# Lane sums of layers 0 and 1 on VectorE, those of layer 2 on GpSimd

## The chip, the cores and the metric

One core of a Trainium2 chip runs the kernel. The metric is the device time of one execution in microseconds (us). The times given are the median of several executions.

## What is computed

A recommendation tower for 2048 rows. Each row has 39 embeddings of 16 numbers, gathered from 39 tables. Three layers of a compressed interaction network follow, then a small dense network:

```python
e = stack([tbl_f[ids[:, f]] for f in range(39)], axis=1)      # 2048 x 39 x 16
x0 = xk = e
for idx, (W, b) in enumerate(params):                         # 3 layers of 128 maps
    z = relu(einsum('bhd,bkd,hks->bsd', x0, xk, W) + b[None, :, None])
    if idx != 2:
        xk = z[:, :64, :]
        direct.append(z[:, 64:, :])
    else:
        direct.append(z)
logit = sum(concatenate(direct, axis=1), axis=-1)             # over the 16 numbers d
h = relu(concatenate([logit, dense_ctx], 1) @ W_top1 + b_top1)
y = relu(h @ W_top2 + b_top2) @ W_top3
```

What the change touches is the sum over d: 64 maps of layer 0, 64 of layer 1 and 128 of layer 2.

## The kernel before

The 2048 rows are 16 tiles of 128. A tile is handled in four steps (q = 0 to 3), each for four of the 16 numbers d, called lanes; a step's columns are 4 lanes x 128 rows = 512 (`CHUNK`). So there are 64 steps. The steps of tiles 1 to 14 run in hardware loops, one on each engine, whose body is one tile.

A step has 24 items in a fixed order, `ITEMS`, and every engine walks through the same list: ten of layer 1, then seven that mix the rest of layer 2's previous step with four of layer 0 for the next step, then the first seven of layer 2. An item is a product of two tensors (VectorE, lines 577 and 598) which TensorE then contracts with weights into `ps_z0`, `ps_z1` or `ps_z2`. Its kind says how precision is kept. A WHOLE item goes into TensorE as it is. For the kinds V and G, ScalarE rounds the product (`hi`, line 698), and the rest (`lo`, line 333) is a subtraction: by VectorE for V, whose product lies in PSUM (`ps_v`), by GpSimd for G, whose product lies in SBUF (`prod`). GpSimd has nine G items a step.

The operands of the products come by DMA: `x0rep` for layers 1 and 2 (SP's queue, line 389, each load released by the product that last read its buffer), and `x0rot` for layer 0 (ScalarE's queue, line 365, three loads a step, issued behind the rounding of item 3, for item 12 of the same step). GpSimd also issues the gathers of the embeddings (line 469), nine or ten a step, spread between its subtractions.

ScalarE applies relu to the three accumulators. `relu_direct` (line 686) writes 64 partitions for layer 0 or layer 1 into `direct[..., 0, :]`, `relu2` (line 691) all 128 for layer 2 into `direct[..., 1, :]`; `direct` has two buffers by the step's parity. GpSimd's `lane_sums` (lines 473 to 502) adds the four lanes of both halves, in two instructions of 128x512 a step (one in a tile's first step), into `lanesum`. It stands in GpSimd's program before its eighth G item (`SUM_PLACE = 7`, item 20) and handles the step before. In a tile's last step a further add (line 501) makes the tile's logits, which SP writes out (`spill`). ScalarE waits for these sums (`s_sum`) before `relu_direct` of layer 0 overwrites the buffer.

After the last step the dense network runs, for four blocks of 512 rows.

Of the kernel before, what the change touches and what calls it, by code (L numbers as in the profile page):

```python
# [39 lines left out]
BT = B // P  # L40
LANES = 4
Q = D // LANES
CHUNK = LANES * P
# [22 lines left out]
DIRECT0_PLACE = 5  # L66
GATHER_PLACE = 3
SUM_PLACE = 7
QUARTERS = [range(F * i // 4, F * (i + 1) // 4) for i in range(4)]
LAG = 3  # L70
H1 = 512
# [7 lines left out]
ALU = mybir.AluOpType  # L79
# [40 lines left out]
def wait_past(eng, sem, value):  # L120

    if not isinstance(value, int) or value > 0:
        eng.wait_ge(sem, value)
# [54 lines left out]
def dlrm_tower(nc, tables, ids, dense_t, ident, w0a, w0b, w1_whole, w2_whole, w_split, cin_bias, wt1, bt1,  # L178
               wt2, bt2, wt3, x0rows, logits, out):
    with ExitStack() as ctx:  # L180
# [6 lines left out]
        def sem(name):  # L187
            return ctx.enter_context(nc.semaphore(name))
# [23 lines left out]
        direct = sb("direct", [P, 2, 2, CHUNK])  # L212
        lanesum = sb("lanesum", [P, 2, CHUNK // 2])
# [57 lines left out]
        s_direct0 = sem("s_direct0")  # L271
        s_direct1 = sem("s_direct1")
        s_direct2 = sem("s_direct2")
        s_add = sem("s_add")
        s_sum = sem("s_sum")
        s_h1 = sem("s_h1")
        s_h1r = sem("s_h1r")
# [11 lines left out]
        CIN_LOADS = 7  # L289

        ADDS = 2 * Q
        block = ctx.enter_context(nc.Block())

        def pair(parity, j):
# [170 lines left out]
        def _(pool):  # L465
# [7 lines left out]
            def lane_sums(t, q):  # L473

                c, half = Q * t + q, CHUNK // 2
                r = direct[:, q % 2, :, :]
                pool.wait_ge(s_direct0, c + 1)
                pool.wait_ge(s_direct1, c + 1)
                pool.wait_ge(s_direct2, c + 1)
                done = ADDS * t + (2 * q - 1 if q else 0)  # L480
                wait_past(pool, s_add, done)
                if q == 0:
                    pool.tensor_tensor(lanesum[:, :, :], r[:, :, 0:half], r[:, :, half:], ALU.add) \
                        .then_inc(s_add, 1)
                    pool.wait_ge(s_add, done + 1)
                else:
                    pool.tensor_tensor(lanesum[:, :, :], lanesum[:, :, :], r[:, :, 0:half], ALU.add) \
                        .then_inc(s_add, 1)
                    pool.wait_ge(s_add, done + 1)
                    pool.tensor_tensor(lanesum[:, :, :], lanesum[:, :, :], r[:, :, half:], ALU.add) \  # L490
                        .then_inc(s_add, 1)
                    pool.wait_ge(s_add, done + 2)
                pool.sem_inc(s_sum, 1)  # L493
                if q == Q - 1:
                    last = isinstance(t, int) and t == BT - 1
                    if last:

                        pool.wait_ge(s_prod, upto(c, at(c, 2, HEAD2 - 1)))
                    else:
                        wait_past(pool, s_spill, 16 * t)  # L500
                    pool.tensor_tensor(all_logits[:, :, P * t:] if last else logit[:, :, :],
                                       lanesum[:, :, 0:P], lanesum[:, :, P:half], ALU.add).then_inc(s_add, 1)

            def step(t, q, tile=None, i=None):
# [4 lines left out]

                start, summed = GATHER_PLACE if q == 2 else 0, SUM_PLACE  # L510
                fields = list(QUARTERS[i]) if tile is not None else []
# [37 lines left out]
        def _(dve):  # L549
# [32 lines left out]
            def product(c, q, k):  # L582
# [12 lines left out]
                if j == 0:  # L595
# [2 lines left out]
                nc.vector.tensor_tensor(out, pair(parity, j), twice(maps), ALU.mult) \  # L598
                    .then_inc(s_prod, 1)

            def step(t, q, late):

                c = Q * t + q
                items = items_of(c)
                for k, (layer, j, kind) in enumerate(items):

                    waits = items is LAST_ITEMS and (layer, j) == (2, 0)
                    while late and (late[0][3] <= k or waits or kind == V):
                        ago, q1, k1, _ = late.pop(0)
                        make_lo(dve, nc.vector.tensor_tensor, c - ago, q1, k1, s_lov)  # L610
                    product(c, q, k)
                    if kind == V:
                        late.append((0, q, k, k + LAG))
                return [(ago + 1, q1, k1, due - len(items)) for ago, q1, k1, due in late]
# [19 lines left out]
            end = CHUNKS - 1  # L634
            for _, q, k, _ in late:
                make_lo(dve, nc.vector.tensor_tensor, end, q, k, s_lov)


            def subtract(dst, x, x_hi, done):
# [22 lines left out]
        def _(act):  # L662
# [25 lines left out]

            def relu2(c, parity, contracted):
                act.wait_ge(s_used, contracted)  # L690
                nc.scalar.activation(direct[:, parity, 1, :], ps_z2[:, :], ACT.Relu,
                                     bias=cb_sb[:, 2:3]).then_inc(s_direct2, 1)

# [7 lines left out]
            def step(t, q):  # L701
                c = Q * t + q
                items = items_of(c)
                more, first = items is not LAST_ITEMS, items is FIRST_ITEMS
                ahead = more and items_of(c + 1) is not LAST_ITEMS
                head = at(c, 2, 0)
                for k, (layer, j, kind) in enumerate(items):
# [17 lines left out]
                    if k == head + MAPS1_PLACE and more:  # L725
                        relu_maps(ps_z0, 0, 0, maps1, upto(c, at(c, 0, I0 - 1)), s_maps1)
                    if k == head + DIRECT0_PLACE and more:
                        wait_past(act, s_sum, c)
                        relu_direct(ps_z0, 0, HALF, (q + 1) % 2, s_direct0)

            act.wait_ge(s_cin_w, 16 * CIN_LOADS)
# [23 lines left out]
            def mlp(n):  # L755
# [19 lines left out]
                act.wait_ge(s_y, n + 1)  # L775
                if isinstance(n, int) and n == 0:
                    act.wait_ge(s_sum, CHUNKS)
                nc.scalar.activation(y_sb[0:1, bass.ds(NB * n, NB)], ps_z2[0:1, :], ACT.Copy).then_inc(s_yc, 1)

            mlp(0)  # L780
# [226 lines left out]
```

## Time and profile before

| | us |
|---|---|
| median of 3 runs | 2556.0 |
| lowest and highest | 2544.34, 2557.56 |
| profiled execution | 2546.58 |
| its span, first to last instruction | 2544.8 |

| engine | busy in the profiled span | instructions |
|---|---|---|
| TensorE (PE) | 94% | 8296 |
| VectorE (DVE) | 87% | 2071 |
| GpSimd (POOL) | 84% | 1332 |
| ScalarE (ACT) | 55% | 1571 |

Times are from the span's start. PE is the matmuls, PEld the weight loads. A wait for several semaphores is put down to the one that came last. TensorE's granted clock is at full speed (2.4 GHz) in nearly the whole span: mean 0.997.

### The profile page before, as it was taken

The numbers are of one execution on the slowest core, as the hardware profiler recorded it, in microseconds if no ns is written. First come the engines' busy times: TensorE is split into PE (matmuls) and PEld (weight loads), VectorE is DVE, ScalarE is ACT, GpSimd is POOL, SyncE is SP. The second block draws the span as 40 slices with busy tenths as digits, with TensorE's granted clock in tenths as the row PEclk, the third lists the DMA queues.
The fourth block names the chain that finished last, engine by engine and source line by source line (L and its number), as shares of the span: only waits on it lengthen the run. The fifth ranks groups of instructions, "written<-read, shape, count | busy, mean of one in ns | idle before, by whom it ended". The sixth has DMA issues, their size and how long they took to land. (4 is left out here: it accounts for less than half of the span.)

```text
span 2544.8 us, 35455 instructions
## 1 busy us (share of the span) xinstructions
PE 2387.3 (94%) x8296; PEld 1531.2 (60%) x8296; DVE 2219.8 (87%) x2071; ACT 1405.5 (55%) x1571; POOL 2138.9 (84%) x1332
## 2 busy tenths in 40 slices
PE   0699999999999999999999999999999999999999
PEld 0366666656666666666666666666666566666655
DVE  0599998999999999999999989999998999999971
ACT  1265565655555565555656555565655555565554
POOL 6589989889998999899998889889988898976660
PEclk9899999999999999999999999999999999999999
DMA  2787778877777877787788778777878877877730
GB/s 64 192 198 199 203 185 188 199 184 196 196 199 179 203 200 187 189 199 203 189 196 198 186 181 202 198 189 199 197 186 181 193 189 188 195 199 192 192 109 0
DMA packets 168370, 466.08 MB, mean 183 GB/s; under 512 B 55160, under 2 KB 69624, under 8 KB 160637
## 3 DMA queue, kind: packets, MB, share of 16 engines
q1 hardware_dynamic: 133670, 348.37, 51.4%
q10 hardware_dynamic: 14632, 111.63, 20.3%
q0 software_dynamic: 19968, 5.15, 2.4%
q14 instruction: 87, 0.71, 0.1%
q8 instruction: 13, 0.21, 0.0%
HBM read 455.13 MB, written 9.84 MB: 183 GB/s over the span
## 5 line engine op out<-in xcount | busy, mean ns | idle before, releaser
L333 POOL TENSOR_TENSOR lo<-prod,hi 128x1024 fp32r<-128x1024 f32 x576 | 1380.8, 2399 | 198.4 <-ACT hi L698 163.9
L598 DVE TENSOR_TENSOR prod<-x0rep,maps 128x1024 f32<-128x1024 f32 x896 | 1065.1, 1215 | 46.6 <-DMA x0rep<-x0rows 41.0
L801 PE MATMUL ps_z<-prod,w_sb 128*128 128x512 f32 (+1 forms) x2176 | 1013.3, 595 | 13.4 <-DVE prod L578 13.4
L698 ACT ACTIVATE hi<-prod 128x1024 fp32r<-128x1024 f32 x576 | 610.0, 1059 | 564.9 <-DVE prod L598 527.4
L843 PE MATMUL ps_z<-hi,w_lo 128*128 128x512 f32 x1792 | 764.2, 426 | 4.8 <-ACT hi L698 3.4
L817 PE MATMUL ps_z<-lo,w_hi 128*128 128x512 f32 x1792 | 700.2, 472 | 71.1 <-POOL lo L333 66.2
L843 PE MATMUL ps_z<-hi,w_hi 128*128 128x512 f32 x1792 | 708.2, 395 | 0.0
L469 POOL DMA_INDIRECT emb<-tbl,ids_sb x624 | 601.1, 963 | 125.6 <-issue 93.7
L801 PEld LDWEIGHTS ps_z<-prod,w_sb 128*128 128x128 f32 (+1 forms) x2176 | 413.3, 190 | 366.1 <-issue 313.8
L698 ACT ACTIVATE hi<-ps_v 128x1024 fp32r<-128x1024 f32 x384 | 394.3, 1027 | 305.3 <-DVE ps_v L598 282.8
L817 PEld LDWEIGHTS ps_z<-lo,w_hi 128*128 128x128 f32 x1792 | 329.9, 189 | 298.0 <-issue 122.8
L598 DVE TENSOR_TENSOR ps_v<-x0rep,maps 128x1024 f32<-128x1024 f32 x384 | 470.2, 1225 | 29.1 <-ACT maps L681 10.3
L843 PEld LDWEIGHTS ps_z<-hi,w_lo 128*128 128x128 f32 x1792 | 336.9, 188 | 108.1 <-issue 29.4
L843 PEld LDWEIGHTS ps_z<-hi,w_hi 128*128 128x128 f32 x1792 | 337.1, 188 | 102.5 <-issue 30.1
L578 DVE TENSOR_TENSOR prod<-ps_x,x0rot 117x1024 f32<-117x1024 f32 (+1 forms) x256 | 266.8, 1084 | 147.4 <-DMA x0rot<-x0rows 142.8
L333 DVE TENSOR_TENSOR lo<-ps_v,hi 128x1024 fp32r<-128x1024 f32 x256 | 311.9, 1218 | 0.2 <-PE ps_z L817 0.2
L681 ACT ACTIVATE maps<-ps_z,cb_sb 64x512 f32<-64x512 f32 x256 | 166.7, 651 | 93.0 <-PE ps_z L801 86.3
L335 DVE TENSOR_TENSOR lo<-ps_v,hi 128x512 fp32r<-128x512 f32 x128 | 87.6, 685 | 17.9 <-issue 10.7
L793 PE MATMUL ps_x<-ident_sb,emb_rot 128*117 128x128 f32 x256 | 40.4, 281 | 65.3 <-ACT emb_rot L669 60.5
L686 ACT ACTIVATE direct<-ps_z,cb_sb 64x512 f32<-64x512 f32 x128 | 86.7, 677 | 18.3 <-POOLq L493 16.1
L336 DVE TENSOR_TENSOR hi<-ps_v,hi 64x512 fp32r<-64x512 f32 x128 | 88.9, 695 | 1.8
L669 ACT ACTIVATE emb_rot<-emb 128x624 f32<-128x624 f32 x48 | 62.6, 1464 | 41.8 <-DMA emb<-tbl,ids_sb 41.8
(60 smaller groups left out, 629.2 us busy)
## 6 DMA issues: line engine op xcount, KB each, us to landing
x0rep<-x0rows SPq DMA_DIRECT2D x640, 256.0 KB, 4.1
x0rep<-x0rows SPq DMA_DIRECT2D x1280, 128.0 KB, 4.4
x0rot<-x0rows ACTq DMA_DIRECT2D x186, 546.0 KB
emb<-tbl,ids_sb POOLq DMA_INDIRECT x624
x0rows<-x0stack ACTq DMA_DIRECT2D x62, 78.0 KB
x0rows<-x0stack ACTq DMA_DIRECT2D x62, 42.0 KB
x0rep<-w_split SPq DMA_DIRECT2D x1, 1920.0 KB, 8.2
logits<-logit SPq DMA_DIRECT2D x15, 128.0 KB, 6.7
```

The costliest lines, as they stand in the source:

```text
L333: op(low, product, high.bitcast(F32), ALU.subtract).then_inc(done, 1)
L335: op(low[:, 0, :], product[:, 0, :], high[:, 0, :].bitcast(F32), ALU.subtract)
L336: op(high[HALF:, 1, :], product[HALF:, 1, :], high[HALF:, 1, :].bitcast(F32), ALU.subtract) \
L469: pool.indirect_dma_start(emb[:, f, :], None, tables[f][:, :], bass.IndirectOffsetOnAxis(ap=ids_sb[:, f:f + 1], axis=0)).then_inc(s_gather ...
L578: nc.vector.tensor_tensor(out[0:ROWS0, 0:tiles, :], ps_x[0:ROWS0, None, :].broadcast_to([ROWS0, tiles, CHUNK]), x0rot[0:ROWS0, 2 * j:2 * j ...
L598: nc.vector.tensor_tensor(out, pair(parity, j), twice(maps), ALU.mult) \
L681: nc.scalar.activation(maps[half:half + HALF, :], z[rows:rows + HALF, :], ACT.Relu, bias=cb_sb[rows:rows + HALF, layer:layer + 1]).then_in ...
L686: nc.scalar.activation(direct[rows:rows + HALF, parity, 0, :], z[rows:rows + HALF, :], ACT.Relu, bias=cb_sb[rows:rows + HALF, layer:layer ...
L698: nc.scalar.activation(hi[:, split_slot(q, c, k, HIS), :, :], product_of(q, c, k), ACT.Copy).then_inc(s_hi, 1)
L801: last = nc.tensor.matmul(z[:, :], w[0:rows, tile, :], x[0:rows, i, :], start=first and i == 0, stop=final and i == len(tiles) - 1)
L817: last = nc.tensor.matmul(z[:, :], w, x, start=False, stop=j == I1 - 1 and i == len(passes) - 1)
L843: nc.tensor.matmul(z[:, :], w[:, row, i, :], hi[:, hi_slot, i, :], start=j == 0 and i == 0 and w is w_lo, stop=False)
```

## The change

The lane sums are split. VectorE adds the lanes of layers 0 and 1 (`sums01`, half 0 of `direct` and `lanesum`), in its own program before item 4 of the next step (`SUM01_PLACE = 4`). GpSimd keeps those of layer 2 (half 1), at their place. Each add becomes 128x256 on either engine. A new semaphore `s_add01` counts VectorE's adds, seven a tile. ScalarE now waits for it before `relu_direct` of layer 0, and for `s_sum` before `relu2`. GpSimd's final add of a tile waits for it as well.

```diff
+SUM01_PLACE = 4
+        ADDS01 = 2 * Q - 1
             def lane_sums(t, q):
                 c, half = Q * t + q, CHUNK // 2
-                r = direct[:, q % 2, :, :]
-                pool.wait_ge(s_direct0, c + 1)
-                pool.wait_ge(s_direct1, c + 1)
+                r, total = direct[:, q % 2, 1, :], lanesum[:, 1, :]
                 pool.wait_ge(s_direct2, c + 1)
                 done = ADDS * t + (2 * q - 1 if q else 0)
                 wait_past(pool, s_add, done)
                 if q == 0:
-                    pool.tensor_tensor(lanesum[:, :, :], r[:, :, 0:half], r[:, :, half:], ALU.add) \
-                        .then_inc(s_add, 1)
+                    pool.tensor_tensor(total, r[:, 0:half], r[:, half:], ALU.add).then_inc(s_add, 1)
                     pool.wait_ge(s_add, done + 1)
                 else:
-                    pool.tensor_tensor(lanesum[:, :, :], lanesum[:, :, :], r[:, :, 0:half], ALU.add) \
-                        .then_inc(s_add, 1)
+                    pool.tensor_tensor(total, total, r[:, 0:half], ALU.add).then_inc(s_add, 1)
                     pool.wait_ge(s_add, done + 1)
-                    pool.tensor_tensor(lanesum[:, :, :], lanesum[:, :, :], r[:, :, half:], ALU.add) \
-                        .then_inc(s_add, 1)
+                    pool.tensor_tensor(total, total, r[:, half:], ALU.add).then_inc(s_add, 1)
                     pool.wait_ge(s_add, done + 2)
                 pool.sem_inc(s_sum, 1)
                 if q == Q - 1:
+                    pool.wait_ge(s_add01, ADDS01 * (t + 1))
...
+            def sums01(t, q):
+                c, half = Q * t + q, CHUNK // 2
+                r, total = direct[:, q % 2, 0, :], lanesum[:, 0, :]
+                dve.wait_ge(s_direct0, c + 1)
+                dve.wait_ge(s_direct1, c + 1)
+                if q == 0:
+                    wait_past(dve, s_add, ADDS * t)
+                    nc.vector.tensor_tensor(total, r[:, 0:half], r[:, half:], ALU.add).then_inc(s_add01, 1)
+                else:
+                    done = ADDS01 * t + 2 * q - 1
+                    dve.wait_ge(s_add01, done)
+                    nc.vector.tensor_tensor(total, total, r[:, 0:half], ALU.add).then_inc(s_add01, 1)
+                    dve.wait_ge(s_add01, done + 1)
+                    nc.vector.tensor_tensor(total, total, r[:, half:], ALU.add).then_inc(s_add01, 1)
+
             def step(t, q, late):
                 for k, (layer, j, kind) in enumerate(items):
+                    if k == SUM01_PLACE and (not isinstance(c, int) or c > 0):
+                        sums01(*((t, q - 1) if q else (t - 1, Q - 1)))
...
+            sums01(BT - 1, Q - 1)
...
             def relu2(c, parity, contracted):
                 act.wait_ge(s_used, contracted)
+                if not isinstance(c, int) or c > 1:
+                    act.wait_ge(s_sum, c - 1)
...
                     if k == head + DIRECT0_PLACE and more:
-                        wait_past(act, s_sum, c)
+                        if first:
+                            pass
+                        elif q == 0:
+                            act.wait_ge(s_add01, ADDS01 * t)
+                        else:
+                            act.wait_ge(s_add01, ADDS01 * t + 2 * q - 1)
                         relu_direct(ps_z0, 0, HALF, (q + 1) % 2, s_direct0)
...
+                    act.wait_ge(s_add01, ADDS01 * BT)
```

## Rows read from the trace of the kernel before

**Rows 1.** The page, part 1: busy us, share of the span, instructions.
```profile
PE 2387.3 (94%) x8296; PEld 1531.2 (60%) x8296; DVE 2219.8 (87%) x2071; ACT 1405.5 (55%) x1571; POOL 2138.9 (84%) x1332
```
**Rows 2.** Waits, whole span: engine line <- waited for: us in total, times, longest.
```profile
DVE prod L578 <- DMA x0rot<-x0rows: 142.8, 59, 47.1
...
PE ps_z L817 <- POOL lo L333: 66.2, 84, 2.2
...
DVE prod L598 <- DMA x0rep<-x0rows: 41.0, 46, 2.4
...
ACT direct L686 <- POOLq L493: 16.1, 28, 1.4
...
DVE ps_v L598 <- ACT maps L681: 10.3, 10, 6.9
DVE ps_v L598 <- DVE hi L336: 9.8, 48, 0.2
```
**Rows 3.** Groups by form: busy us, mean ns of one | idle before, releasers.
```profile
L333 POOL TENSOR_TENSOR lo<-prod,hi 128x1024 fp32r<-128x1024 f32 x576 | 1380.8, 2399 | 198.4 <-ACT hi L698 163.9 <-PE ps_z L817 12.2 <-POOL lanesum L490 9.7
...
L490 POOL TENSOR_TENSOR lanesum<-lanesum,direct 128x512 f32<-128x512 f32 x48 | 62.8, 1308 | 3.8
...
L640 DVE TENSOR_TENSOR lo<-x0rep,hi 128x512 fp32r<-128x512 f32 x16 | 11.2, 701 | 49.4 <-ACT hi L761 49.4
L501 POOL TENSOR_TENSOR logit<-lanesum 128x256 f32<-128x256 f32 x15 | 10.9, 730 | 3.7 <-POOL lanesum L490 3.7
```
**Rows 4.** Timeline, VectorE, near the end: start us, us, engine, line, tiles, [idle before].
```profile
2463.70 1.23 DVE L640 TENSOR_TENSOR w_lo<-x0rep,w_hi 128x1024 fp32r<-128x1024 f32 x1 [0.88 <-ACT w_hi L748]
2469.68 1.60 DVE L640 TENSOR_TENSOR w_lo<-x0rot,w_hi 128x1024 fp32r<-128x1024 f32 x1 [4.75 <-ACT w_hi L750]
2472.14 0.82 DVE L640 TENSOR_TENSOR lo<-x0rep,hi 128x512 fp32r<-128x512 f32 x1 [0.85 <-ACT hi L761]
```
**Rows 5.** Timeline, GpSimd, the same stretch.
```profile
2463.80 3.38 POOL L333 TENSOR_TENSOR lo<-prod,hi 128x1024 fp32r<-128x1024 f32 x1
2468.93 1.27 POOL L487 TENSOR_TENSOR lanesum<-lanesum,direct 128x512 f32<-128x512 f32 x1 [1.74 <-ACT direct L691]
2470.28 2.13 POOL L490 TENSOR_TENSOR lanesum<-lanesum,direct 128x512 f32<-128x512 f32 x1
```
**Rows 6.** Timeline, VectorE and GpSimd, at the start.
```profile
18.83 4.16 DVE L621 TENSOR_TENSOR w_lo<-x0rep,w_hi 128x3840 fp32r<-128x3840 f32 x1 [2.31 <-ACT w_hi L732]
...
17.89 0.95 POOL L469 DMA_INDIRECT emb<-tbl,ids_sb  x1 [0.30 <-issue]
19.14 4.66 POOL L469 DMA_INDIRECT emb<-tbl,ids_sb  x1 [0.30 <-issue]
```
**Rows 7.** Timeline, third step (q = 2) of tile 7, which began at 1201.32.
```profile
1205.98 1.21 DVE L598 TENSOR_TENSOR prod<-x0rep,maps 128x1024 f32<-128x1024 f32 x1
...
1206.71 4.77 POOL L333 TENSOR_TENSOR lo<-prod,hi 128x1024 fp32r<-128x1024 f32 x2
...
1207.11 1.22 DVE L598 TENSOR_TENSOR ps_v<-x0rep,maps 128x1024 f32<-128x1024 f32 x1
...
1207.41 1.15 ACTq L365 DMA_DIRECT2D x0rot<-x0rows  x3
...
1220.54 1.23 DVE L578 TENSOR_TENSOR prod<-ps_x,x0rot 117x1024 f32<-117x1024 f32 x1 [1.59 <-DMA x0rot<-x0rows]
```
**Rows 8.** Timeline of q = 0, 1, 3 of tile 7: product 4, GpSimd's subtraction near it.
```profile
1133.25 2.43 POOL L333 TENSOR_TENSOR lo<-prod,hi 128x1024 fp32r<-128x1024 f32 x1
...
1134.51 1.22 DVE L598 TENSOR_TENSOR ps_v<-x0rep,maps 128x1024 f32<-128x1024 f32 x1
...
1170.62 1.22 DVE L598 TENSOR_TENSOR ps_v<-x0rep,maps 128x1024 f32<-128x1024 f32 x1
...
1171.94 2.42 POOL L333 TENSOR_TENSOR lo<-prod,hi 128x1024 fp32r<-128x1024 f32 x1
...
1243.24 1.22 DVE L598 TENSOR_TENSOR ps_v<-x0rep,maps 128x1024 f32<-128x1024 f32 x1
...
1243.93 2.43 POOL L333 TENSOR_TENSOR lo<-prod,hi 128x1024 fp32r<-128x1024 f32 x1
```

More of the change, by code:

```diff
@@ L274, in dlrm_tower @@
         s_add = sem("s_add")
+        s_add01 = sem("s_add01")
         s_sum = sem("s_sum")
```

## The prediction, made before the changed kernel was run

> **What bounds the kernel now.** I read the page's busy shares first, then the list of waits, then the timeline of one tile (four steps) on VectorE and GpSimd. By busy share TensorE comes first, VectorE second and GpSimd third, each above 80% [rows 1], so none can be dismissed. The list of waits says more [rows 2]. TensorE's largest wait inside the loop is for GpSimd's `lo`: 66.2 us, 84 times. VectorE's are for DMA: 142.8 us in 59 waits for `x0rot`, of which one is 47.1 us in the ramp at the start, and 41.0 us for `x0rep`. Without that one this is 95.7 + 41.0 = 136.7 us over 62 steps, or 2.2 us a step.
>
> The two sets of waits lie side by side, and the question is which ring sets the pace. In the timeline ScalarE issues the three `x0rot` loads of a step at 1207.41, behind product 3; VectorE needs them at its product 12, which starts at 1220.54 after a wait of 1.59 us [rows 7]. All VectorE work from there to the next product 3 is back to back. So the ring "product 3, rounding, `x0rot` load, product 12, the rest of the step" is closed by VectorE and DMA alone; GpSimd isn't in it. TensorE's wait for `lo` is then slack of a follower: it would wait elsewhere if `lo` came sooner. I take VectorE with its loads as the bound.
>
> **What is removed.** A full-width lane sum on GpSimd takes 1308 ns [rows 3]. Its half (256 columns) has the shape of the final add, 730 ns [rows 3]. A tile has seven such sums (one, then two in each of three steps), so GpSimd is relieved of 7 x 0.58 = 4.0 us a tile, 64 us in 16 tiles: 1.15 us ahead of each of three steps, 0.58 us ahead of the fourth. The final add of 128x256 stays. ScalarE's wait for GpSimd's sums before `relu_direct` of layer 0, 16.1 us in 28 waits [rows 2], goes, as the new waits are for VectorE adds made some 17 products earlier. What would be late next on ScalarE is nothing: the rounding behind it is used only by GpSimd's item 23, which stands behind item 20 in GpSimd's queue. None of this lies in the ring above. The most it can give is the few places where VectorE waits for TensorE by way of the maps, 10.3 us in 10 waits [rows 2]. Some of that is of the ramp, so I put the relief at 7 us, between 0 and the 16.1 of ScalarE's wait.
>
> **What is added.** VectorE gets the same seven adds a tile, 128x256, placed ahead of product 4 of each step: one add in a tile's second step, two in the others, since the sums of a step are made in the next one. A two-operand VectorE op takes 0.70 us for 512 columns and 1.23 us for 1024 [rows 3, 4], so by that slope an estimate of 0.43 us for 256. The second add waits for the first one's semaphore, for which the nearest row is the wait of a product for `hi` L336, 9.8 us in 48 times, 0.20 us each [rows 2]. Neighbours overlap by 0.08 us: product 3 runs 1.21 us from 1205.98, and product 4 starts at 1207.11 [rows 7]. A pair thus costs 0.43 + 0.20 + 0.35 = 0.98 us, a single add 0.35 us. Queued behind the adds on VectorE are product 4 and all that follows; who waits for those is ScalarE's rounding, then GpSimd and TensorE.
>
> Unhindered, this is hidden: it stands behind product 3, whose rounding releases the `x0rot` load, and ahead of product 12, which waits 1.59 us for it. 0.98 is less than 1.59. If the cover were gone, 3 x 0.98 + 0.35 = 3.3 us a tile would show, 53 us in all.
>
> The new waits themselves are met early. `s_direct0` and `s_direct1` of a step are set before VectorE begins the next. GpSimd's final add, for which the single add waits, runs a whole step before it, and GpSimd's wait for `s_add01` in its last step is for adds some 16 products back. The write of `direct` for layer 2 waits for a sum two steps old. SP's `spill` still waits for GpSimd's final add, only sooner. No DMA is moved or passed.
>
> **The hidden price.** In the steady loop every VectorE operation reads one operand from PSUM (`maps`, `ps_v` or `ps_x`). The new adds are the first that read two operands from SBUF (`lanesum` and `direct`) while GpSimd computes. The trace has such meetings at its end [rows 4, 5]. VectorE's subtraction at 2463.70 started 0.10 us ahead of GpSimd's `lo`: VectorE took its usual 1.23 us, GpSimd 3.38 instead of 2.4. The one at 2469.68 found GpSimd's lane sum running until 2470.20: VectorE took 1.60 instead of 1.23, so it started in earnest at about 2470.05, and GpSimd's next sum, begun at 2470.28, took 2.13 instead of 1.3. The one at 2472.14, with that sum running until 2472.41, took 0.82 instead of 0.69. In each the second comer stood still until the first was done, to within 0.15 us. At the start VectorE's subtraction at 18.83 took its normal 4.16 us, while the gather begun at 19.14 took 4.66 instead of 0.95 [rows 6].
>
> The Trainium skill, SBUF — State Buffer, section Who interferes with whom, states the same: a VectorE instruction with two SBUF inputs and a GpSimd instruction that reads SBUF exclude each other, and whichever is issued first keeps the shared port to its end. The trace agrees (3.38 and 1.60 us); by the rule the change costs time, without it the adds would be hidden.
>
> So each add may wait for a GpSimd op of 2.4 us, and GpSimd's `lo` alone, 1380.8 us [rows 3], fill 54% of the span. The bounds for one add are 0 and 2.4 us of blocking; where in them it falls I read from the timeline, with GpSimd's ops moved earlier by its relief, as GpSimd waits for item 18 each step and so keeps its phase.
> - Third step of a tile (q = 2): the add asks at 1207.11; GpSimd runs two `lo` back to back from 1206.71 for 4.77 us [rows 7], in the changed kernel from 1206.13 (0.58 sooner). The first ends at 1208.5. The first add is blocked 1.3 us and ends at 1208.8. GpSimd's second `lo` is already queued and takes the port, and the second add, which asks 0.2 us later, waits for all of it, to 1211.1. Product 4 starts at 1211.45, 4.3 us late. Cover is 1.6 here and 2.2 on average: 2.1 to 2.7 us show.
> - Fourth (q = 3): the add asks at 1243.24, GpSimd's `lo` (1243.93, 1.15 sooner: 1242.78) ends at 1245.2 [rows 8]. Blocked 1.8 us, and a gather follows, so the second add goes free: 2.8 us against a cover of 1.6 to 2.2, 0.6 to 1.2 show.
> - First (q = 0): asks at 1134.51; `lo` (1133.25 less 1.15) ends at 1134.5 [rows 8]. Here free; this phase varies with the loop's turn, so 1.0 to 1.9 us, under or just over the cover: 0.1.
> - Second (q = 1): the single add asks at 1170.62, `lo` begins at 1171.94 less 1.15 = 1170.79 [rows 8]. VectorE is first by 0.17 us and pays 0.35, hidden. If GpSimd is first, it pays 2.8 and some 0.6 show.
>
> Sum for a tile: 2.4 + 0.9 + 0.1 + 0 = 3.4 us; over 15 tiles 51 us, less the relief of 7: +44 us, which I round down to +41 for meetings that fall better in the first and last tiles. The profiled execution took 2546.58 us (span 2544.8, 1.8 around it); it becomes 2588. It lies 9.4 below the median of the three runs (2556.0), so in terms of medians the forecast is 2597.
>
> **The rivals.**
> - Relief wins. If GpSimd's `lo` set the pace, all of its 64 us, bounded by TensorE's 66.2 us of waits, would come off, less a few: 2556 - 60 = 2496. For it speaks that TensorE is the busiest and waits for GpSimd. Against it, that VectorE waits for DMA in the same steps, in a ring without GpSimd.
> - Hidden both ways. The adds slip between GpSimd's ops or the exclusion is milder for short ops, and the DMA wait covers them: 2556 - 8 = 2548. Against it stand four meetings, none mild.
> - Worse: the exclusion takes every add. The second step pays its 0.6, and gathers block second adds in the first and fourth (up to 0.65 each): 3.4 + 1.9 = 5.3 us a tile, 80 us, 2556 + 73 = 2629. It decides once GpSimd's `lo` starts over 0.17 us earlier than worked out.
> - The change does what it says if VectorE shows 112 new adds and GpSimd's are 128x256; nothing speaks against that.
>
> **Chances.** Forecast (2565 to 2620) 0.58; worse 0.12; hidden 0.18; relief 0.12. The range is to leave out no more than 2 in 10: from 2540, which takes in the hidden case, to 2640. About 0.5% (13 us) is what a measurement of this kernel can tell from no change. Slower by more: 0.58 + 0.12 = 0.70; within: 0.18; faster: 0.12.
>
> **What would show it.** VectorE's new adds: mean clearly above 0.43 us, in the third step one near 2.5 us or GpSimd's `lo` ending just before it starts; if all are 0.43, the exclusion is refuted. The `x0rot` wait before product 12 shrinks or vanishes, above all in third and fourth steps. GpSimd's sums: 0.73 us; some `lo` of 2.8. ScalarE's wait for GpSimd at `relu_direct` is gone. TensorE's waits grow in the same steps. If the time falls by 40 us or more and the `x0rot` waits stay, the ring was read wrong.

## The result, and the profile after

| | before | after |
|---|---|---|
| median, four runs each | 2551.78 us | 2595.33 us |
| lowest and highest | 2544.34, 2557.56 | 2592.16, 2600.12 |
| profiled execution | 2546.58 us | 2593.48 us |
| span | 2544.8 us | 2591.7 us |

The median before is of four executions here, one more than the 2556.0 us ahead of the prediction. The changed kernel takes 1.0185 times as long, 95% interval 1.0147 to 1.0224. The two profiled executions differ by 46.9 us; the forecast was +41. The engines' busy times after, from the page (compare [rows 1]):

```profile
PE 2409.8 (93%) x8296; PEld 1521.3 (59%) x8296; DVE 2388.6 (92%) x2183; ACT 1406.8 (54%) x1571; POOL 2077.4 (80%) x1332
```

VectorE has 112 instructions more, the new adds, and 169 us more of busy time; GpSimd has 62 us less. The adds alone, from the groups by form:

```profile
L612 DVE TENSOR_TENSOR lanesum<-lanesum,direct 128x256 f32<-128x256 f32 x48 | 82.4, 1717 | 0.0
...
L614 DVE TENSOR_TENSOR lanesum<-lanesum,direct 128x256 f32<-128x256 f32 x48 | 58.7, 1223 | 1.6
...
L608 DVE TENSOR_TENSOR lanesum<-direct 128x256 f32<-128x256 f32 x16 | 43.5, 2721 | 0.0
...
L487 POOL TENSOR_TENSOR lanesum<-lanesum,direct 128x256 f32<-128x256 f32 x48 | 36.0, 750 | 2.6 <-ACT direct L711 1.8
```

Together they are 184.6 us for 112 adds. The shortest among them take 0.42 us, so 47 us is their own length and 138 us is time in which they stood still. A group's mean (1717, 1223, 2721 ns) is a mixture: single adds lie between 0.42 and 3.35 us. GpSimd's sums are 0.75 us as forecast, against 1308 ns [rows 3].

What became of the waits, from the list of waits (compare [rows 2]):

```profile
PE ps_z L843 <- POOL lo L336: 78.6, 113, 2.1
DVE prod L577 <- DMA x0rot<-x0rows: 73.5, 14, 47.0
...
DVE prod L597 <- DMA x0rep<-x0rows: 4.2, 8, 1.0
```

VectorE's wait for `x0rot` went from 142.8 us to 73.5 (47 of it is the one in the ramp), that for `x0rep` from 41.0 to 4.2: the delay ate them. TensorE waits 12 us more for `lo`, although GpSimd has less to do. ScalarE's wait for GpSimd's sums at `relu_direct`, 16.1 us before, is no longer in the list.

Here are the meetings in tile 7, from the timeline of VectorE (product 3, adds, product 4 of steps q = 0 to 3):

```profile
1160.77 1.21 DVE L597 TENSOR_TENSOR prod<-x0rep,maps 128x1024 f32<-128x1024 f32 x1
1161.90 1.04 DVE L612 TENSOR_TENSOR lanesum<-lanesum,direct 128x256 f32<-128x256 f32 x1
1162.98 0.43 DVE L614 TENSOR_TENSOR lanesum<-lanesum,direct 128x256 f32<-128x256 f32 x1
...
1197.74 2.99 DVE L608 TENSOR_TENSOR lanesum<-direct 128x256 f32<-128x256 f32 x1
1200.66 1.22 DVE L597 TENSOR_TENSOR ps_v<-x0rep,maps 128x1024 f32<-128x1024 f32 x1
...
1235.07 1.53 DVE L612 TENSOR_TENSOR lanesum<-lanesum,direct 128x256 f32<-128x256 f32 x1
1236.63 2.50 DVE L614 TENSOR_TENSOR lanesum<-lanesum,direct 128x256 f32<-128x256 f32 x1
1239.06 1.22 DVE L597 TENSOR_TENSOR ps_v<-x0rep,maps 128x1024 f32<-128x1024 f32 x1
...
1273.47 3.33 DVE L612 TENSOR_TENSOR lanesum<-lanesum,direct 128x256 f32<-128x256 f32 x1
1276.83 0.42 DVE L614 TENSOR_TENSOR lanesum<-lanesum,direct 128x256 f32<-128x256 f32 x1
```

and GpSimd beside it, the same kernel and the same steps:

```profile
1160.22 2.43 POOL L336 TENSOR_TENSOR lo<-prod,hi 128x1024 fp32r<-128x1024 f32 x1
1162.81 0.97 POOL L472 DMA_INDIRECT emb<-tbl,ids_sb  x1 [0.16 <-issue]
...
1197.04 0.96 POOL L472 DMA_INDIRECT emb<-tbl,ids_sb  x1 [0.16 <-issue]
1198.03 2.42 POOL L336 TENSOR_TENSOR lo<-prod,hi 128x1024 fp32r<-128x1024 f32 x1
...
1233.87 4.98 POOL L336 TENSOR_TENSOR lo<-prod,hi 128x1024 fp32r<-128x1024 f32 x2
...
1273.13 0.96 POOL L472 DMA_INDIRECT emb<-tbl,ids_sb  x1 [0.16 <-issue]
1274.10 2.41 POOL L336 TENSOR_TENSOR lo<-prod,hi 128x1024 fp32r<-128x1024 f32 x1
```

In q = 0 GpSimd's subtraction ends at 1162.65 and the add at 1162.94, 0.29 us later. In q = 2 two subtractions in a row hold up one add each, as forecast: VectorE's two adds end at 1236.60 and 1239.13. In q = 1 and q = 3 the add asks while only a gather runs, 0.29 and 0.63 us before the subtraction starts, and still waits for all of that subtraction (1200.45 and 1276.51, plus 0.28 and 0.29). That was not foreseen.

The whole difference can be laid out step by step. The table is worked out from VectorE's timeline, means over the 14 tiles of the loop. "Late" is how much later product 4 starts after product 3 than before the change. "Waits before" are VectorE's waits ahead of products 4 to 6 and 12 of that step before the change, nearly all of them for `x0rep` and `x0rot`. "Growth" is how much longer the step became.

| step | late: forecast | late: measured | waits before | left of them after | growth: forecast | growth: measured |
|---|---|---|---|---|---|---|
| q = 0 | 1.0 to 1.9 | 1.63 | 1.64 | 0.06 | 0.1 | -0.06 |
| q = 1 | 0.35 | 2.86 | 2.64 | 0.09 | 0 | -0.04 |
| q = 2 | 4.3 | 3.97 | 1.86 | 0.16 | 2.4 | 2.12 |
| q = 3 | 2.8 | 3.38 | 2.51 | 0.38 | 0.9 | 0.78 |

In each row the growth is the lateness less the waits that it used up, to within 0.5 us. The row of q = 3 is the one furthest off; there VectorE's other idle time fell too, from 1.64 to 1.31 us, most of it at the turn of the loop. The four growths add up to 2.80 us a tile, 45 us in 16 tiles, against 46.9 measured.

### The profile page after: what moved, and what is told of

Its sections match the earlier page's. It is cut to its first block and busy times, and to the rows that moved or that the text cites. A ratio compares the mean times of both kernels' runs of the same rounds, so it can differ in the third digit from the quotient of the medians.

```text
span 2591.7 us, 35799 instructions
## 1 busy us (share of the span) xinstructions
PE 2409.8 (93%) x8296; PEld 1521.3 (59%) x8296; DVE 2388.6 (92%) x2183; ACT 1406.8 (54%) x1571; POOL 2077.4 (80%) x1332
## 5 line engine op out<-in xcount | busy, mean ns | idle before, releaser
L843 PE MATMUL ps_z<-lo,w_hi 128*128 128x512 f32 x1792 | 704.9, 474 | 87.7 <-POOL lo L336 78.6
L577 DVE TENSOR_TENSOR prod<-ps_x,x0rot 117x1024 f32<-117x1024 f32 (+1 forms) x256 | 266.4, 1082 | 73.5 <-DMA x0rot<-x0rows 73.5
L819 PEld LDWEIGHTS ps_x<-ident_sb,emb_rot 128*117 128x117 f32 x256 | 36.0, 184 | 80.9 <-issue 66.0
```

What stands on the lines that cost most here:

```text
L577: nc.vector.tensor_tensor(out[0:ROWS0, 0:tiles, :], ps_x[0:ROWS0, None, :].broadcast_to([ROWS0, tiles, CHUNK]), x0rot[0:ROWS0, 2 * j:2 * j ...
L843: last = nc.tensor.matmul(z[:, :], w, x, start=False, stop=j == I1 - 1 and i == len(passes) - 1)
```

## Experiments

The theory had three parts: the relief of GpSimd is worth little; what costs is the exclusion of VectorE's operations with two operands in SBUF; and it shows where VectorE's ring through the `x0rot` load has no wait left to cover it. Each kernel below is the changed or the earlier kernel with one thing altered; of longer edits the diff shows the main lines, with "..." for the rest. A ratio is to the kernel before, measured beside it. The median of that kernel was 2551.79 to 2569.03 us on these occasions, so experiments are compared by their ratios.

**1. The relief alone.** GpSimd sums only layer 2, and nobody sums layers 0 and 1 (that part of the logits stays zero).

```diff
-                        sums01(*((t, q - 1) if q else (t - 1, Q - 1)))
...
+            nc.vector.memset(lanesum[:, 0, :], 0).then_inc(s_add01, 1)
```

> The relief alone: GpSimd adds only layer 2 (128x256), and nobody adds the lanes of layers 0 and 1 (that half of lanesum is zeroed once, so their logits are left out), ScalarE waits for no such add. Theory (VectorE and its x0rot loads are the ring that sets the pace, GpSimd isn't in it): 2538 to 2552 us, 0 to 14 below the kernel before; VectorE's waits for x0rot stay near 140 us in all, TensorE still waits for lo somewhere. Rival (GpSimd's lo sets the pace): its 64 us come off, about 2490 to 2500.

Measured: 2545.65 us, 0.9948 of the kernel before (0.9917 to 0.9979). Its list of waits:

```profile
DVE prod L577 <- DMA x0rot<-x0rows: 156.4, 62, 45.9
...
PE ps_z L834 <- POOL lo L336: 55.5, 77, 2.1
```

GpSimd's busy time falls from 2138.9 to 2073.2 us, and of these 66 us 13 reach the end (0.52% of 2565; 5 to 21 by the interval). VectorE's wait for `x0rot` grows by 14 us in exchange: where GpSimd got faster, VectorE waits for its load. The rival in which `lo` sets the pace falls.

**2. The same adds with one operand in SBUF.** The second operand of each add is read from PSUM (a part of `maps1`), so its values are not the sums; number, size, place and waits of the adds stay.

```diff
+                x = total if isinstance(t, int) and t == BT - 1 and q == Q - 1 else maps1[:, 0:half]
...
-                    nc.vector.tensor_tensor(total, total, r[:, 0:half], ALU.add).then_inc(s_add01, 1)
+                    nc.vector.tensor_tensor(total, x, r[:, 0:half], ALU.add).then_inc(s_add01, 1)
...
```

> The changed kernel with VectorE's adds of the same length and place, but the second operand read from PSUM (maps1) instead of lanesum, so one operand from SBUF is left; the sums of layers 0 and 1 come out as other numbers. Theory (an op with two SBUF operands and GpSimd's exclude each other, and that is the whole price): each add 0.42 to 0.45 us, GpSimd's ops undisturbed, x0rot waits of 40 to 60 us in the loop remain, 2538 to 2552 us. Rival (it is the adds' own length, their semaphores or later products that cost): adds may be 0.43 but the time stays near 2595.

Measured: 2557.45 us, ratio 0.9975 (0.9943 to 1.0008); the time lies 5 us above the range expected, with the kernel before at 2565.08 beside it. VectorE's groups by form:

```profile
L615 DVE TENSOR_TENSOR lanesum<-maps,direct 128x256 f32<-128x256 f32 x47 | 19.9, 424 | 1.6
L613 DVE TENSOR_TENSOR lanesum<-maps,direct 128x256 f32<-128x256 f32 x47 | 19.6, 418 | 0.0
...
L609 DVE TENSOR_TENSOR lanesum<-direct,maps 128x256 f32<-128x256 f32 x16 | 6.6, 414 | 0.0
...
L615 DVE TENSOR_TENSOR lanesum<-lanesum,direct 128x256 f32<-128x256 f32 x1 | 2.5, 2512 | 0.0
```

All 110 adds of this form take 0.41 to 0.43 us in the same company of subtractions. The last line is one of the two adds after the last step, which kept both operands in SBUF: 2.51 us (the other took 0.50). So the loss of 1.85% is the exclusion; without it the same adds, together with the relief, cost no measurable time. The waits for `x0rot` are back (145.6 us in 61).

**3. One reduction instead of the adds.** A way to do the whole work with one operand in SBUF: VectorE reduces a step's four lanes in one instruction into `part`, and once a tile reduces the four parts.

```diff
...
-                    nc.vector.tensor_tensor(total, total, r[:, 0:half], ALU.add).then_inc(s_add01, 1)
-                    dve.wait_ge(s_add01, done + 1)
-                    nc.vector.tensor_tensor(total, total, r[:, half:], ALU.add).then_inc(s_add01, 1)
+                r = direct[:, q % 2, 0, :].rearrange("p (l n) -> p n l", l=LANES)
+                nc.vector.tensor_reduce(part[:, q, :], r, mybir.AxisListType.X, ALU.add).then_inc(s_add01, 1)
...
+                    nc.vector.tensor_reduce(lanesum[:, 0, 0:P], part[:, :, :].rearrange("p q n -> p n q"),
+                                            mybir.AxisListType.X, ALU.add).then_inc(s_add01, 1)
...
```

> A full version: VectorE sums the four lanes of a step in one tensor_reduce (512 elements in, 128 out, one SBUF operand) and once a tile the four partial sums in a second one. Theory: no exclusion, one reduce about 0.70 us (more if the strided read costs), 0.7 us a step and 0.9 more in one step of four, all under the x0rot wait: 2538 to 2555 us. Rival (what VectorE adds costs by its length): 0.9 us x 62 = 55 us above the kernel before, near 2605.

Measured: 2552.98 us, ratio 0.9962 (0.9938 to 0.9985), the lowest ratio of a version that does the whole work, 0.4% under the kernel before. VectorE's groups by form:

```profile
L607 DVE TENSOR_REDUCE part<-direct 128x128 f32<-128x512 f32 x64 | 70.3, 1099 | 0.0
...
L611 DVE TENSOR_REDUCE lanesum<-part 128x128 f32<-128x512 f32 x16 | 17.1, 1071 | 0.7
```

The reduction takes 1.10 us and not the 0.70 that a two-operand operation of 512 columns takes [rows 3]; that part of the expectation missed. It is 1.03 to 1.12 us in all 80 cases, so it never waits for GpSimd. The Trainium skill, SBUF — State Buffer, section Who interferes with whom, says that a `tensor_reduce` never contends with GpSimd on this chip, and a VectorE instruction with at most one SBUF input, outside the two-port modes, neither; this trace and that of experiment 2 agree.

**4. The adds at another place.** They stand ahead of item 18, so behind the product that waits for `x0rot`, where the waits before product 12 can't cover them; the adds meet few subtractions there.

```diff
-SUM01_PLACE = 4
+SUM01_PLACE = 18
```

> The changed kernel with the adds ahead of product 18 instead of product 4: behind product 12, outside the shadow of the x0rot load, and at a moment when GpSimd waits for ScalarE's rounding of item 18, which the adds hold up. Theory: hardly any blocking there (adds 0.42 to 0.6 us on average), the x0rot waits of 1.4 us a step stay whole, and the adds' own 3.3 us a tile lie in the ring: 53 us minus the relief, 2595 to 2612. Rival (there is slack everywhere on VectorE, only blocking costs): near 2550.

Measured: 2570.78 us, ratio 1.0031 (1.0007 to 1.0055): the expectation was too high by 24 us or more. The adds are nearly free (by step 0.42 to 0.45 us on average, 0.71 in q = 1) and the `x0rot` waits are whole, as expected:

```profile
DVE prod L577 <- DMA x0rot<-x0rows: 158.1, 61, 46.9
```

VectorE got 3.5 us of adds more a tile than in experiment 1, but the tile grew by 1.8 us (37.53 a step against 37.08). Other waits gave way in their place: the waits for `x0rep` ahead of products 5 and 6 fell from 0.47 to 0.28 us a step, and the wait at the turn of the loop, ahead of the stacked `lo` of q = 3, from 1.55 to 0.83 us. So the wait for `x0rot` is not the only slack in VectorE's ring.

**5. GpSimd's gathers earlier.** The gathers of a step are shared out over its first eight subtractions instead of all nine, which moves GpSimd against VectorE.

```diff
-                        take = -(-len(fields) // (len(mine) - n))
+                        take = -(-len(fields) // max(len(mine) - 1 - n, 1))
```

> The changed kernel with GpSimd's gathers of a step shared out over its first eight subtractions instead of nine, so that none stands between the last subtraction of a step (item 23) and the first of the next (item 1), near which VectorE's adds fall. In the changed kernel the single add of a tile's second step took 2.99 us although it asked during a gather, 0.28 us before the subtraction. Theory A (a subtraction that stands ready behind a gather holds the port from its issue on, so whoever asks during the gather waits for both): with the gather gone the single add asks during item 23's subtraction, gets the port as that ends and takes 0.5 to 0.7 us. Theory B (the add loses against any subtraction that starts while it waits): it still takes 2.5 to 3.0 us. The time moves little by either, as that step's wait for x0rot covers it: 2580 to 2597 us.

Measured: 2554.62 us, ratio 1.0022 (0.9992 to 1.0052). The expectation missed: nearly all of the loss is gone, with the split of the sums untouched. The adds, from VectorE's groups by form:

```profile
L612 DVE TENSOR_TENSOR lanesum<-lanesum,direct 128x256 f32<-128x256 f32 x48 | 70.0, 1459 | 0.0
...
L608 DVE TENSOR_TENSOR lanesum<-direct 128x256 f32<-128x256 f32 x16 | 26.0, 1626 | 0.0
L614 DVE TENSOR_TENSOR lanesum<-lanesum,direct 128x256 f32<-128x256 f32 x48 | 24.7, 515 | 1.6
```

They take 120.7 us instead of 184.6, so 64 us less. The single add of q = 1 takes 1.78 us, which neither theory of the expectation gave: it met the subtraction of item 1 itself, 1.5 us before its end. In q = 2, where the change costs most, the pair takes 1.04 + 0.58 us instead of 1.51 + 2.50: product 4 is 1.6 us late there instead of 4.0, under the cover of 1.85. Here the phase of two engines that exclude each other was worth nearly half of the 138 us in which the adds stood still.

**6. The gathers earlier in the kernel before, and 7. with the reduction.** Does the gathers' place help by itself? The same line is changed in both.

> The kernel before, with one edit: the gathers of a tile are shared out over its first eight subtractions on GpSimd instead of nine. It leaves GpSimd's twelve additions per tile as they were. Theory A, the gathers' place helps by itself (it came to the changed kernel with a gain of about 40 us, most of which was then not the additions'): this kernel ends at 2510 to 2535. Theory B, the gathers' place only shortens the additions' blocks in the changed kernel: this one ends within 12 us of the kernel before, 2540 to 2565, with the waits of VectorE for x0rot and of TensorE for lo as they were.

> VectorE adds the lanes of layers 0 and 1 by one reduction per step with one operand in SBUF, and the gathers are shared out over the first eight subtractions. If the gathers' place is a gain of its own, it comes on top of the reduction's 10 us: 2500 to 2530. If it only shortens what VectorE's two-operand additions wait for, it does nothing here, where no such addition is left: 2535 to 2560, with reductions of 1.10 us each as without it.

Measured: 2575.78 us, ratio 1.0044 (1.0013 to 1.0075), and 2565.47 us, ratio 0.9984 (0.9955 to 1.0012). Both lie some 5 to 11 us above the ranges of theory B, as the kernel before itself took 2569.03 us beside them. The gathers' place helps neither; the kernel before becomes a little slower by it. So the 1.6% of experiment 5 are what VectorE's adds had lost to GpSimd, and the reduction, which loses nothing, has nothing to win.

**8. The ring: the `x0rot` load two items later,** in the kernel before (with one wait added in SP's queue, so that it doesn't load rows before they are stored).

```diff
-ROT_PLACE = 3
+ROT_PLACE = 5
```

> The kernel before with ScalarE's issue of the x0rot loads behind the rounding of item 5 instead of item 3, some 2.6 us later in each step (SP also waits for the rows to be stored before it loads x0rep, a wait met long before). Theory (the ring product 3, rounding, x0rot load, product 12, rest of the step sets the pace rigidly): VectorE's wait for x0rot grows from 1.4 to near 4 us a step and the time by up to 2.6 x 62 = 160 us, at least 100. Rival (the wait for x0rot is slack like TensorE's, another ring sets the pace): under 40 us more.

Measured: 2668.08 us, ratio 1.0440 (1.0403 to 1.0477), +116 us. VectorE's wait for the load:

```profile
DVE prod L580 <- DMA x0rot<-x0rows: 272.1, 62, 44.9
```

The wait grows from 1.35 to 1.70 us a step (by q) to 3.02 to 4.15, and the step from 37.17 to 39.07 us: 1.90 x 62 = 118 us. GpSimd and TensorE got no more work. So VectorE's ring through this load paces the kernel, as the forecast took it.

**9 and 10. The load earlier,** at item 1, in the kernel before and with the reduction of experiment 3.

```diff
-ROT_PLACE = 3
+ROT_PLACE = 1
```

> The kernel before with the x0rot loads issued behind the rounding of item 1, some 3.3 us earlier. Theory: the x0rot wait vanishes, but these loads now share the DMA engines with the last x0rep loads (items 4 to 6), whose waits grow; the DMA bytes of the stretch are the same, so between 25 us faster and 25 us slower, with the waits moved from x0rot to x0rep. Rival (the ring is nothing but latency): 1.4 x 62 = 85 us faster.

> The version with VectorE's tensor_reduce (1.1 us a step, one SBUF operand, no blocking) together with the x0rot loads issued behind item 1. Theory: if the early issue moves the waits to x0rep at items 5 and 6, the reduce at item 4 stands just ahead of them and hides there; 2530 to 2560 us. Rival (VectorE's own work is now the bound): above 2565.

Measured: 2700.35 us, ratio 1.0586 (1.0547 to 1.0626), and 2667.97 us, ratio 1.0450 (1.0403 to 1.0496). Both expectations missed. The waits of the first:

```profile
DVE prod L598 <- DMA x0rep<-x0rows: 250.1, 76, 9.9
...
DVE prod L578 <- DMA x0rot<-x0rows: 65.2, 8, 45.8
```

The wait for `x0rot` is nearly gone outside the ramp (19 us in 7), but the one for `x0rep` ahead of product 6 is 2.4 to 5.2 us a step. Three loads of 546 KB now run while `x0rep` of the first items is due. That they take the DMA engines from it is what the two lines suggest; it wasn't tested apart.

**11. When does a queued subtraction shut the add out?** In the changed kernel GpSimd drains before the subtraction of item 1, so that the subtraction isn't issued while the gather runs.

```diff
+                    if k == 1:
+                        pool.drain()
                     make_lo(pool, pool.tensor_tensor, c, q, k, s_log)
```

> The changed kernel, with GpSimd made to finish the gather before the subtraction of item 1 is issued to it. Theory: a subtraction that stands issued behind a running gather already shuts VectorE's two-operand addition out. Then the addition of step q=1, asked during the gather, takes about 0.42 us instead of 2.99, and the first of q=3 too, while in q=0 and q=2, where a subtraction or addition is itself running, they stay at 1.3 to 2.5 us; the time is 2570 to 2590. Rival: it is the order of asking or chance, and not what stands issued. Then the addition of q=1 stays above 2.5 us and the time within 8 us of the changed kernel's 2595.

Measured: 2765.35 us, ratio 1.0764 (1.0728 to 1.0800). The time missed by far. In the timeline of a step q = 1, GpSimd:

```profile
1296.05 0.96 POOL L472 DMA_INDIRECT emb<-tbl,ids_sb  x1 [0.16 <-issue]
1301.50 2.37 POOL L336 TENSOR_TENSOR lo<-prod,hi 128x1024 fp32r<-128x1024 f32 x1 [4.50 <-ACT hi L720]
```

and VectorE:

```profile
1296.72 0.42 DVE L610 TENSOR_TENSOR lanesum<-direct 128x256 f32<-128x256 f32 x1
```

The add asks during the gather, as in the changed kernel, and takes 0.42 us instead of 2.99. All 32 adds that asked during a gather did so. But GpSimd then stands for 4.50 us, and TensorE's wait for `lo` rises from 78.6 to 236.8 us, which is about the lost time. The row puts the 4.50 us down to ScalarE's `hi`, but that had ended at 1297.89, so it isn't what GpSimd waited for; the drain is the likely cause. Since the subtraction now starts 2.5 us or more behind the add, the run agrees with the theory but doesn't show by itself that it was the standing in line that mattered.

**12. The same with a wait for the adds.** GpSimd was to hold the subtraction back until the adds are done.

```diff
+                    if n == 1 and q in (1, 3):
+                        pool.wait_ge(s_add01, ADDS01 * t + 2 * q - 1)
                     make_lo(pool, pool.tensor_tensor, c, q, k, s_log)
```

> The changed kernel, with one wait: in steps q=1 and q=3 the second subtraction of GpSimd is not issued until VectorE's additions of the step have ended. It then starts about 0.2 us later than now in q=1 (at 6.3 us of the step instead of 6.07) and 0.2 to 3 us later in q=3. Theory, a subtraction that stands issued behind a running gather shuts the two-operand additions out: they are asked during the same gather as now, and go free, 0.42 to 0.45 us in q=1 instead of 2.99 and 0.42 + 0.42 in most steps of q=3; q=0 and q=2 stay at 1.3 and 1.5 + 2.5 us. The time is 2575 to 2592, since the q=1 block cost nothing and q=3's 0.8 us per tile. Rival, the gather itself shuts them out, or the order of asking has nothing to do with it: the addition of q=1 keeps over 1 us, because the gather runs 0.26 us beyond its start and the subtraction follows within 0.6 us.

Measured: 2608.20 us, ratio 1.0149 (1.0090 to 1.0208), and the add of q = 1 takes 3.00 us. This decides nothing: `n` counts GpSimd's own items of the step from 0, the first being item 1 and the second item 3. So the wait stood before the subtraction of item 3, which starts at 10.9 us of step q = 1, 2.1 us after the add has ended anyway. The subtraction of item 1 started at 6.08 us of the step, as without the edit. The run is a repetition of the changed kernel, whose ratio it gives again within the intervals.

**What the traces decide instead.** The timelines of both engines give for each two-operand add what GpSimd did when it asked, and ScalarE's gives when the rounding (`hi`) ended that GpSimd's next subtraction needs. From that end on the subtraction is called ready. The table covers all 112 adds of the kernel after, and beside them those of experiments 5, 11 and 12 that bear on the question:

| when the add asks | adds | their length |
|---|---|---|
| A. a GpSimd add or subtraction runs, nothing has been ready directly behind it for over 0.03 us | 53 (after), 57 (5) | ends 0.28 or 0.29 us after that one's end |
| B. a subtraction runs, the next has been ready for 2.2 us and follows directly; the add asks 0.45 to 0.73 us before the first ends | 9 (5) | 3.10 to 3.37; ends 0.29 us after the second |
| C. a gather runs, a subtraction ready for 2.2 us or more follows directly and starts 0.15 to 0.66 us after the add | 27 (after), 26 (12) | 2.86 to 3.37; ends 0.29 us after that subtraction |
| D. the same, but it starts 0.69 to 0.82 us after the add | 2 (after), 2 (12) | 0.42 or 0.43 |
| E. a gather runs, a second gather follows, the next subtraction starts 2.06 to 2.09 us after the add | 26 (after), 28 (5), 26 (12) | 0.42 or 0.43 |
| F. GpSimd idle, waiting for a semaphore; its next subtraction starts 0.08 to 0.68 us after the add | 4 (after), 18 (5), 4 (11) | 0.42 or 0.43 |

Rows C and F are the test that run 12 was meant to be. Of the 26 adds of row F 12 asked at most 0.58 us ahead of the next subtraction, within the distances of row C: the add is shut out where a ready subtraction stands directly behind what GpSimd runs, and free where it waits for its semaphore. Rows C and F differ in a second thing, a gather or nothing at the moment of asking. Row B has no gather in it and shows the same exclusion.

One more comparison keeps even that equal. Row A takes in one add near the end of experiment 5 that met two subtractions in a row, like those of row B, but with a second one that had only just become ready. VectorE, GpSimd and ScalarE there:

```profile
2461.85 0.49 DVE L612 TENSOR_TENSOR lanesum<-lanesum,direct 128x256 f32<-128x256 f32 x1
...
2459.64 4.96 POOL L336 TENSOR_TENSOR lo<-prod,hi 128x1024 fp32r<-128x1024 f32 x2 [0.17 <-ACT hi L718]
...
2460.76 1.06 ACT L718 ACTIVATE hi<-prod 128x1024 fp32r<-128x1024 f32 x1
```

and in a case of row B:

```profile
1094.15 3.32 DVE L612 TENSOR_TENSOR lanesum<-lanesum,direct 128x256 f32<-128x256 f32 x1
...
1092.45 4.73 POOL L336 TENSOR_TENSOR lo<-prod,hi 128x1024 fp32r<-128x1024 f32 x2
...
1090.88 1.06 ACT L718 ACTIVATE hi<-prod 128x1024 fp32r<-128x1024 f32 x1 [0.22 <-DVE prod L597]
```

In the first the `hi` of the second subtraction ends within 0.03 us before the add asks, and the add gets in between the two. In the second it ended 2.21 us before, and the add waits for both. The first add asked nearer to the second subtraction (0.16 us against 0.63) and still was free, so nearness alone isn't what shuts it out. The kernel after and experiments 4, 11 and 12 have one such add each, with the same outcome (0.48 to 0.50 us). Why the four adds of row D went free isn't shown: theirs was ready too, and only the distance differs from row C.

The clearest case of row F, from experiment 5, q = 2, VectorE:

```profile
1206.65 1.20 DVE L612 TENSOR_TENSOR lanesum<-lanesum,direct 128x256 f32<-128x256 f32 x1
1207.88 0.42 DVE L614 TENSOR_TENSOR lanesum<-lanesum,direct 128x256 f32<-128x256 f32 x1
```

and GpSimd:

```profile
1205.19 2.37 POOL L336 TENSOR_TENSOR lo<-prod,hi 128x1024 fp32r<-128x1024 f32 x1 [0.74 <-PE ps_z L843]
1207.98 2.60 POOL L336 TENSOR_TENSOR lo<-prod,hi 128x1024 fp32r<-128x1024 f32 x1 [0.42 <-ACT hi L718]
```

The add is first by 0.10 us and pays nothing; the subtraction pays 0.2 us (2.60 instead of 2.4).

## Why the prediction was right, and where it wasn't

- **The bound.** VectorE's ring through the `x0rot` load sets the pace: shown by experiment 8 (+116 us for a load two items later) and by the table of steps. The ring has more slack than the one wait counted as its cover, as experiment 4 shows: the waits for `x0rep` and the loop's turn give way too.
- **The relief.** Forecast 7 us of 64, measured 13 (experiment 1). The interval, 5 to 21, takes in the forecast; the reasoning held, as VectorE waits for `x0rot` instead.
- **The adds' own length.** Forecast 0.43 us each, measured 0.42. The wait between the two of a pair was forecast at 0.20 us and is 0.03 (1236.60 to 1236.63 in the timeline above), so an unhindered pair moves product 4 by 0.79 us, not 0.98 (experiments 2 and 11: 1.92 less 1.13).
- **The exclusion.** It is the whole price, shown by experiment 2. Each of the 53 adds that met a running GpSimd operation waited for its end. (The meetings read in the trace before fit this to within 0.18 us, not 0.15: GpSimd's sum from 2470.28 took 2.13 us instead of 1.31, and VectorE's operation ended at 2471.28.)
- **Third step, q = 2.** Forecast 4.3 late and 2.4 of it showing, measured 3.97 and 2.12. This step alone is 34 of the 47 us (2.12 x 16). One part of the reading was off: the second subtraction did not stand queued when the first add asked, its `hi` ended 1.18 us later. Had it been ready, the first add might have waited for both, as the nine of row B did.
- **Fourth step, q = 3.** Forecast 2.8 late and 0.9 showing, measured 3.38 and 0.78. The size came out, but by another path, which is luck. GpSimd's subtraction was to move 1.15 us ahead against VectorE by the relief, as it did in q = 1 (by 1.03 us); here it moved by 0.06, from 0.69 to 0.63 us behind the point where the add asks. So the add of tile 7 did not meet a running subtraction, as worked out, but a gather with a ready subtraction behind it, and waited for both: 3.33 us. Why GpSimd's phase hardly moved in this step stays open.
- **First step, q = 0.** Within the forecast: 1.63, and nothing shows.
- **Second step, q = 1: this step of the forecast failed.** It said that VectorE is first by 0.17 us and pays 0.35. VectorE was first by 0.29 us, and the add took 2.99 us in all 14 tiles. Being first doesn't count against a subtraction that has stood ready directly behind what GpSimd runs. The rival "worse" had named this price, 2.8 us for a GpSimd that comes first, with 0.6 of it showing. It showed nothing, because the waits in this step were 2.64 us and not the 1.6 to 2.2 used as cover everywhere. Two errors of the same step cancelled.
- **"Gathers block second adds", also in the rival "worse",** did not happen: the 26 adds that found a gather running and a second gather behind it took 0.42 or 0.43 us.
- **The sum.** Forecast 3.4 us a tile in 15 tiles less 7, rounded down to +41; measured 2.80 a tile with the relief in it, 45 in 16 tiles, of 46.9. That the sum is this near owes something to the two errors of q = 1 and to q = 3.

What stays open: why the gathers' shift makes the kernel before slower by 0.4%, what GpSimd waited for after its drain (4.50 us in the step shown), and why a ready subtraction behind a gather shuts the add out at 0.66 us but not at 0.69 and more (rows C and D).

## What to carry to other kernels

Before moving an elementwise operation from GpSimd to VectorE, count its operands in SBUF: with two of them it stands still for whatever add or subtraction GpSimd has running, or standing ready directly behind what runs, here 0.42 us of work for up to 3.35 us of time, while with one operand, or as a reduction, it costs its own length. Read the loss step by step as lateness less the waits that stood behind it; a busy share or a mean duration shows neither. If the operands can't be changed, shift the phase of the two engines: one line that moved the gathers took 64 us of blocking away.

## What the runs showed of the hardware that was not expected

- A GpSimd subtraction that stands ready directly behind a gather or another subtraction shuts out VectorE's two-operand add although it has not started: 62 adds that asked 0.15 to 0.68 us ahead of its start took 2.86 to 3.37 us (rows B and C). The Trainium skill, SBUF — State Buffer, section Who interferes with whom, says that the issue order decides who blocks. The traces agree only if issue is taken to come before the start in the profile, some time after the subtraction is ready: one held by a semaphore left the add free at 0.08 us ahead, and four adds that asked 0.69 to 0.82 us ahead of a ready one were free as well.
- A gather by itself holds up no such add (26 in the kernel after, 53 in experiment 4, all 0.42 to 0.45 us). The other way round it is held up: in the weight preparation of all 14 traces, a gather that began 0.13 to 1.28 us into VectorE's two-operand subtraction of 4.2 us took 3.75 to 4.84 us instead of 0.95 and ended 0.81 or 0.82 us after it.
- An add that waited ends 0.28 or 0.29 us after the GpSimd operation, less than its own 0.42 us.
- A reduction that reads 512 columns with a stride of 128 elements takes 1.10 us, against 0.70 us for a two-operand operation that reads 512 columns in order [rows 3].
